# FFN weights transposed inside the latent attention steps, a new order of the FFN, and latent projections of the first half ahead of the last tile

**Profile.** The page is one execution under the profiler, slowest core; times in us unless marked ns, Lnnn a source line. Parts: engine busy times, 40 slices in busy tenths (PEclk is TensorE's granted clock), DMA queues, the critical chain, the costliest instruction groups (busy, mean ns, idle before and its releaser), DMA issues. The chain is left out here.

```text
span 1909.5 us, 46556 instructions
## 1 busy us (share of the span) xinstructions
PE 1813.8 (95%) x16704; PEld 1155.4 (61%) x16704; DVE 1271.3 (67%) x2122; ACT 849.0 (44%) x1824; POOL 676.2 (35%) x702
## 2 busy tenths in 40 slices
PE   3799999999999999996999999999999999899998
PEld 3577767766766776774365555556565555454553
DVE  8566666666566666664377777777777775479874
ACT  5466666666666666664323233232323233241111
POOL 4677777777777777752000000000000000000000
PEclk9899999999999999998999999999999999999999
DMA  4233434443444444331412121211111110010000
GB/s 149 84 112 116 117 118 118 119 124 116 118 120 120 123 120 122 103 84 40 149 45 68 60 59 55 68 60 51 47 49 51 49 40 21 13 65 6 12 11 17
DMA packets 118316, 148.78 MB, mean 78 GB/s; under 512 B 48064, under 2 KB 80448, under 8 KB 118272
## 3 DMA queue, kind: packets, MB, share of 16 engines
q1 hardware_dynamic: 112128, 115.45, 21.0%
q0 software_dynamic: 6144, 32.79, 4.9%
HBM read 106.50 MB, written 35.40 MB: 74 GB/s over the span
## 5 line engine op out<-in xcount | busy, mean ns | idle before, releaser
L1446 DVE CUSTOM_DVE_ANT_0 shift<-scores,maskrow 128x1601 f32<-128x1601 f32 x256 | 467.7, 1827 | 316.5 <-PE scores L1345 316.5
L1490 ACT ACTIVATE probsT<-tring 128x512 f32<-128x512 f32 (+1 forms) x896 | 444.3, 571 | 152.6 <-PE tring L1366 135.8
L1258 POOL TENSOR_SCALAR shift<-shift,negmax 128x1601 f32<-128x1601 f32 x256 | 410.5, 1607 | 202.2 <-DVE negmax L1446 198.2
L508 PE MATMUL rope_ps<-xT,wslot 128*128 128x512 f32 x1024 | 467.7, 600 | 4.7 <-DMA wslot<-in_wq_rope 4.7
L1366 PE MATMUL tring<-ident,shift 128*128 128x128 f32 x3072 | 393.2, 278 | 10.9 <-POOL shift L1258 8.3
L1366 PEld LDWEIGHTS tring<-ident,shift 128*128 128x128 f32 x3072 | 334.6, 141 | 49.4 <-ACT probsT L1490 14.2
L508 PEld LDWEIGHTS rope_ps<-xT,wslot 128*128 128x128 f32 x1024 | 185.0, 190 | 204.0 <-issue 203.9
L489 POOL COPY vpair<-vnat 64x32 f32 (+1 forms) x256 | 53.0, 207 | 670.2 <-PE out_ps L544 616.9
L1345 PE MATMUL scores<-kslot,qslot 96*128 96x512 bf16 (+1 forms) x1024 | 218.7, 336 | 13.4 <-DVE negmax L1446 7.6
L688 ACT ACTIVATE aprobs<-aprobs 128x512 f32<-128x512 f32 x128 | 80.6, 630 | 258.4 <-DVE aprobs L618 258.4
L1380 PE MATMUL opsum<-probsT,vslot 128*17 128x256 f32 x3072 | 185.6, 380 | 0.6 <-issue 0.6
(11 more groups left out here) (152 smaller groups left out, 1947.6 us busy)
## 6 DMA issues: line engine op xcount, KB each, us to landing
kparts_scratch<-kpart POOLq DMA_DIRECT2D x48, 400.2 KB, 4.9
kslot<-kparts_scratch SPq DMA_DIRECT2D x128, 150.1 KB
wslot<-in_wq_rope SPq DMA_DIRECT2D x64, 256.0 KB, 2.6
vslot<-in_ctx_v SPq DMA_DIRECT2D x128, 110.5 KB, 2.2
kfull<-in_ctx_kT POOLq DMA_DIRECT2D x16, 800.5 KB, 8.3
kslot<-kparts_scratch SPq DMA_DIRECT2D x128, 100.1 KB
wdeq_scratch<-wdone SPq DMA_DIRECT2D x28, 256.0 KB, 2.0
wslots<-wdeq_scratch SPq DMA_DIRECT2D x28, 256.0 KB, 3.0
```

Source lines behind the costliest of these rows:

```text
L508: last = nc.tensor.matmul(rope_ps[half][:], wslot[s][:, ch, :], xT[:, ch, half * 512:(half + 1) * 512], start=(ch == 0), stop=(ch == DC - 1))
L1258: g.tensor_scalar(shift[j][:, 0:CTX_LEN], shift[j][:, 0:CTX_LEN], -1.0, negmax[:, j:j + 1], ALU.mult, ALU.add).then_inc(moved, 1)
L1446: v.tensor_tensor_reduce(out=shift[j][:, 0:CTX_LEN], in0=sc_flat[:, 0:CTX_LEN], in1=maskrow[:], scale=-1.0, scalar=3.0e38, op0=ALU.add, op ...
L1490: a.activation(dst, src, ACT.Exp).then_inc(exped, 1)
```

**Starting point.**

| | before |
|---|---|
| median of 3 runs | 1911.98 us (1911.46 to 1912.22) |
| profiled execution, its own time | 1911.09 us |
| span in the trace | 1909.5 us |
| PE busy | 1813.8 us (95%) |
| DVE busy | 1271.3 us (67%) |
| ACT busy | 849.0 us (44%) |

**Reference program.**

```python
x = x + xattn(layernorm(x), ctx_1024, ctx_1024, mask)      # 16 x 64 tokens, 512 wide, context 1601
x = x + attn(layernorm(x), Wq_down, ..., Wo)               # below
x = x + ffn(layernorm(x), W0, bias0, W1, bias1)

def attn(x, ...):                                          # 128 heads of 4, latent 64, rope 64
    c_q, c_kv = x @ Wq_down, x @ Wkv_down
    q_c, k_c, v_c = c_q @ Wq_up, c_kv @ Wk_up, c_kv @ Wv_up
    q_r, k_r = x @ Wq_rope, x @ Wk_rope
    scores = (q_c . k_c + q_r . k_r) / scale
    return (softmax(scores) . v_c) @ Wo

def ffn(X, W0, bias0, W1, bias1):                          # W0 1792 x 512, W1 512 x 1792, bfloat16
    # quant_dequant: fp8 round trip with one scale per row and chunk of 128
    D = gelu(quant_dequant(X) @ quant_dequant(W0).T + bias0)
    return quant_dequant(D) @ quant_dequant(W1).T + bias1
```

**Modification.**

1. Each dequantised piece is transposed on TensorE in the latent step after it is done, in the PSUM buffer of the first head (`tr_ps[0]`), and copied by ScalarE into `wT`, which keeps all 28 pieces. The DRAM scratch of the weights and its transfers are gone, and the FFN transposes no weights. The FFN matmuls read `wT` with strides.
2. The FFN has a new order: heads of tiles 0 to 5 are projected, tile 0 goes up, heads of tiles 6 and 7 are projected, tile 1 goes up. The normalisation runs in three groups (tiles 0-1, 2-5, 6-7), each with its own square root on ScalarE. The last tile's down projection, its additions and its store go in two halves of the columns, and the gelu of the last tile stands ahead of the copies of tile 6.
3. In the latent projections, layer norm, transposes and the projections of the first 512 tokens run before the last tile's cross attention result is added.

```diff
-                "wslots": wslots,
+                "wT": mid.enter_context(nc.sbuf_tensor("wT", [P, PIECES, PIECE * P], F32)),
...
-            i = PAIRS - 1
-            dve.wait_ge(xa_in, 64)
-            link(v.tensor_tensor(heads_of(X[:, i, :]), heads_of(X[:, i, :]), heads_in_order(xa[:]), ALU.add))
-            link(v.bn_stats(bn[:, i, :], X[:, i, :]))
-            layer_norm(nc, dve, link, X, (0, PAIRS), bn, mv, var, std, rstd, newt, var_ready, std_ready, 1, False)
-            for i in range(PAIRS):
+            def normalise(i):
                 if i >= 2:
                     dve.wait_ge(tr_ready, i - 1)
                 v.tensor_scalar(xn[:, i % 2, :], X[:, i, :], mv[:, i, 0:1], rstd[:, i:i + 1],
                                 ALU.subtract, ALU.mult).then_inc(xn_ready, 1)
 
+            layer_norm(nc, dve, link, X, (0, EARLY), bn, mv, var, std, rstd, newt, var_ready, std_ready, 1)
+            for i in range(EARLY - 1):
+                normalise(i)
+            i = EARLY
+            dve.wait_ge(xa_in, 64)
+            link(v.tensor_tensor(heads_of(X[:, i, :]), heads_of(X[:, i, :]), heads_in_order(xa[:]), ALU.add))
+            layer_norm(nc, dve, link, X, (i, i + 1), bn, mv, var, std, rstd, newt, var_ready, std_ready, 2)
+            for i in range(EARLY - 1, PAIRS):
+                normalise(i)
+
...
+            for i in range(EARLY - 1):
+                turn(i)
             pe.wait_ge(w_in, 16 * 7)
-            for q in range(4):
+            for q in proj_order:
+                if q == 1:
+                    for i in range(EARLY - 1, PAIRS):
+                        turn(i)
+                pe.wait_ge(tr_copied, PAIRS if q % 2 else PAIRS // 2)
...
+            def turn_piece(k, q):
+
+                pe.wait_ge(piece_chain, Q_STAGES * k + Q_STAGES)
+                pe.wait_ge(pt_ready[0], q)
+                for j in range(PIECE):
+                    last = nc.tensor.transpose(tr_ps[0][:, j, :], wdone[:, j * P:(j + 1) * P], ident[:])
+                last.then_inc(piece_turned, 1)
+
...
+                if piece_before is not None:
+                    pe.wait_ge(piece_copied, piece_before + 1)
                 if not first and old:
                     turn(q - 1, 0)
                 if new:
                     rope(q, s, 1)
                 if not first and old:
                     turn(q - 1, 1)
+                if piece is not None:
+                    turn_piece(piece, q)
                 if new:
                     score(q, s)
                 if not first and old:
...
+            with pe.Fori(2, PIECES) as k:
+                for s in range(2):
+                    step(PIECE_STEPS * k + TURN_AT + s, s, piece=None if s else k, piece_before=k if s else None)
...
-                        wait_count(dve, piece_stored, 16 * k)
+                        wait_count(dve, piece_turned, k)
...
+            def copy_piece(k):
+                act.wait_ge(piece_turned, k + 1)
+                dst = wT[:, bass.ds(k, 1), :].rearrange("p o (c n) -> p (o c) n", c=PIECE)
+                nc.scalar.copy(dst, tr_ps[0][:]).then_inc(piece_copied, 1)
...
+        EARLY = 6
+        norm_groups = ((0, 2), (2, EARLY), (EARLY, PAIRS))
+        last_halves = (slice(0, DM // 2), slice(DM // 2, DM))
+        w1T = wT[:, W0_PIECES:, :].rearrange("p k n -> p (k n)").rearrange("p (r c n) -> p c r n", c=FC, n=P)
...
+        def project_ps(i):
+
+            return (up_ps + down_ps + down_ps)[i]
...
+            add_heads(0)
+            add_heads(1)
+            norm(0)
+            quantise_x(0)
+            add_heads(2)
+            add_heads(3)
+            quantise_x(1)
+            add_heads(4)
+            add_heads(5)
+            norm(1)
+            quantise_x(LAG)
             dve.wait_ge(b_in, 32)
             add_bias(0)
-            quantise_x(LAG)
             quantise_h(0)
+            for i in range(EARLY, PAIRS):
+                add_heads(i)
+            add_bias(1)
+            norm(2)
             for i in range(PAIRS):
-                if i + 1 < PAIRS:
+                if 1 <= i < PAIRS - 1:
                     add_bias(i + 1)
                 if i + 1 + LAG < PAIRS:
                     quantise_x(i + 1 + LAG)
                 if i >= 1:
-                    finish(i - 1)
+                    finish(i - 1, 0, slice(0, DM))
                 if i + 1 < PAIRS:
                     quantise_h(i + 1)
-            finish(PAIRS - 1)
+            for k, cols in enumerate(last_halves):
+                finish(PAIRS - 1, k, cols)
 
+            def root(group):
+
+                lo, hi = norm_groups[group]
+                act.wait_ge(var_ready, group + 1)
+                nc.scalar.activation(std[:, lo:hi], var[:, lo:hi], ACT.Sqrt).then_inc(std_ready, 1)
...
+                if kind == "h" and g == 0 and PAIRS - LAG <= i < PAIRS - 1:
...
+                nc.scalar.copy(dst, src).then_inc(t_copied, 1)
+                if (kind, i) == ("heads", 3):
+                    root(0)
+                if (kind, i) == ("x", 0):
+                    root(1)
+                if (kind, i) == ("x", LAG - 1):
+                    gelu(0)
+                    root(2)
+                if kind == "h" and g == 0 and i + LAG < PAIRS:
                     gelu(i + 1)
 
...
-                if i >= 4:
-                    pe.wait_ge(wo_added, i - 3)
+                if i >= EARLY:
+                    pe.wait_ge(wo_added, i - 1)
                 for ch in range(DC):
-                    last = nc.tensor.matmul(up_ps[i % 4][:], rowT[:, i % 2, ch, :], wo[:, ch, :],
+                    last = nc.tensor.matmul(project_ps(i)[:], headsT[:, i % 2, ch, :], wo[:, ch, :],
...
+                if i == 0:
+                    pe.wait_ge(wo_added, g + 1)
+                else:
                     pe.wait_ge(up_read, 4 * (i - 1) + g + 1)
                 for ch in range(DC):
-                    last = nc.tensor.matmul(up_ps[g][:, 0:hi - lo], rowT[:, i % 2, ch, :], w0T[:, ch, lo:hi],
+                    last = nc.tensor.matmul(up_ps[g][:, 0:hi - lo], rowT[:, i % 2, ch, :],
+                                            wT[:, lo // P:hi // P, ch * P:(ch + 1) * P],
...
+            def down(i, k, cols):
+
+                if i < 2:
+                    pe.wait_ge(wo_added, EARLY + i + 1)
+                else:
+                    pe.wait_ge(down_read, i + k - 1)
                 for ch in range(FC):
-                    last = nc.tensor.matmul(down_ps[i % 2][:], hT[:, ch, :], w1T[:, ch, :],
+                    last = nc.tensor.matmul(down_ps[(i + k) % 2][:, cols], hT[:, ch, :],
+                                            w1T[:, ch, cols.start // P:cols.stop // P, :],
                                             start=(ch == 0), stop=(ch == FC - 1))
                 last.then_inc(down_ready, 1)
...
-                turn(heads_out[:, i, :], "heads", i, 0)
+            for i in range(EARLY):
+                turn_heads(i)
                 if i >= 1:
                     project(i - 1)
-            project(PAIRS - 1)
-            for k in range(W_FIRST):
-                turn_weights(k)
-            pe.wait_ge(wo_added, PAIRS)
-            for i in range(LAG):
-                turn_x(i)
-                for g in range(len(spans)):
-                    up(i, g)
-            for k in range(W_FIRST, PIECES):
-                turn_weights(k)
+            turn_heads(EARLY)
+            project(EARLY - 1)
+            turn_heads(EARLY + 1)
+            turn_x(0)
+            for g in range(len(spans)):
+                up(0, g)
+                if g == 1:
+                    turn_x(1)
+            project(EARLY)
+            project(EARLY + 1)
+            for g in range(len(spans)):
+                up(1, g)
```

More of the change, by code:

```diff
@@ L40 @@
 PIECE_AT = 2
-W_FIRST = 18
-WSLOTS = 14
+TURN_AT = PIECE_AT + PIECE_STEPS
 Q_STAGES = 9
@@ L102, in build @@
                 t = latent_tensors(nc, c)
-                phase_latent_projections(nc, a, X, ident, xattn, qc_d, kc_d, t)
-                phase_latent_attention(nc, a, ident, qc_d, kc_d, t, heads_out, wdeq, ahead)
-            phase_ffn(nc, a, X, ident, heads_out, wdeq, ahead, out)
+                phase_latent_projections(nc, a, X, ident, xattn, qc_d, kc_d, t, ahead["wT"])
+                phase_latent_attention(nc, a, ident, qc_d, kc_d, t, heads_out, ahead)
+            phase_ffn(nc, a, X, ident, heads_out, ahead, out)
 def quantise_tensors(sb, nch, tag):
@@ L203, in latent_tensors, with phase_latent_projections @@
     }
-def phase_latent_projections(nc, a, X, ident, xattn, qc_d, kc_d, t):
+def phase_latent_projections(nc, a, X, ident, xattn, qc_d, kc_d, t, wT):
     with ExitStack() as c:
@@ L219, in phase_latent_projections @@
         lat = sb("lat", [P, TOK])
-        cstage = [sb(f"cstage{i}", [P, TOK]) for i in range(8)]
+        cstage = [wT[:, 2 * i:2 * i + 2, :].rearrange("p a n -> p (a n)") for i in range(8)]
         bn, mv = sb("bn2", [P, PAIRS, 6]), sb("mv2", [P, PAIRS, 2])
```

(143 more changed lines are left out.)

15 lines of the change are left out of this document (1 added, 14 removed).

**Forecast.** The prediction took TensorE to bound the kernel at all three places, the latent steps, the FFN and the projections. Its terms, +12 - 12 - 3.5 - 1.5 = -5 us, gave 1907 us, between 1901 and 1913.

**Outcome.** The kernel needs nearly the same time, 0.43% less.

| | before | changed |
|---|---|---|
| median | 1912.05 us (6 runs, 1911.46 to 1912.26) | 1903.62 us (6 runs, 1899.89 to 1905.28) |
| profiled execution, its own time | 1911.09 us | 1904.53 us |
| span in the trace | 1909.5 us | 1903.0 us |
| PE busy | 1813.8 us | 1811.9 us |

The ratio is 0.9957 with an interval of 0.9946 to 0.9968: 0.43% faster, 8.4 us.

A forecast was written before the change was run, and what follows sets the result against it.

The forecast's parts named there:

- four terms: Whole kernel: +12 us in the latent steps, -12 in the FFN's first part, -3.5 at the end, -1.5 in the projections.
- The sign: Whole kernel: faster, by -5 us; chances 0.55 for faster by over 0.2%, 0.38 for within 0.2%, 0.07 for slower.
- Twelve microseconds more in the latent steps: Latent steps: 28 pieces, each with four transposes at 0.43 us among matmuls, add 12 us; ScalarE takes the copies aside.
- Twelve microseconds less in the FFN's first part: FFN: tile 2's first up span starts near 1703 us on the old clock instead of 1714.83, 12 us gained.
- the date of tile 0's hidden rows: FFN's first part: by the new order and the old durations, tile 0's hidden rows are ready near 1695 us.
- ScalarE held at the third root: FFN: ScalarE, which keeps its order, holds at the third norm's root before it can copy x of tile 2.
- Three and a half microseconds at the end: FFN's end: gelu of tile 7 ahead of tile 6's copies and the halved last down projection give back about 3.5 us.
- One and a half microseconds in the projections: Latent projections: first transposes start about 1.5 us before 896.78, and the last tile's addition hides under matmuls.

**Why the prediction was right, and where its steps were off.**

The forecast was 1907 us, between 1901 and 1913, from -5 us in four terms. The kernel took 1903.62 us, 8.4 us less than before. The sign and the trade came as forecast, and three of the four terms came within 1 us; the gain in the FFN's first part was larger.

**The main cause of the outcome** is a trade on TensorE, which bounds both stages. The weights' transposes cost the latent steps 12.6 us (697.57 us instead of 684.95 from the first scores to the FFN), and the FFN, without them and in its new order, became 19.6 us shorter (258.40 us instead of 277.97). With each piece's transposes doubled the same stretch of steps grew by another 12.40 us, so the cost is TensorE's time. With the weights moved but the FFN's beginning left in the old order the kernel took 1918.40 us, slower than before, with TensorE idle 9.63 and 6.46 us for VectorE; so the new order is needed. How much the new order would bring with the weights still turned in the FFN was not run.

**Twelve microseconds more in the latent steps: right.** The forecast priced a piece, four transposes among matmuls, at 0.43 us, the distance of two starts in the FFN. The steps show the same 0.43 us; 28 pieces make 12.0 of the 12.6 us. ScalarE's copies and the shared PSUM buffer cost next to nothing: the first set of transposes with its copies cost 12.62 us, a second set without copies 12.40. A piece had cost 0.75 us in the FFN (21 us for 28, paced by ScalarE's copies) and costs 0.43 in the steps.

**Twelve microseconds less in the FFN's first part: mis-sized.** The forecast had tile 2's first up span start near 1703 us in the time of the old trace, instead of 1714.83. The changed FFN starts 13.07 us later than the old one, so the measured 1708.30 us is 1695.23 in that time: 19.6 us gained and not 12. The slow clock after the wait took 2.9 us back, which leaves 16.7. The step that failed is the date of tile 0's hidden rows (the quantised input of its down projection). The forecast had them near 1695 us; VectorE ended them at 1702.02 us, which is 1688.95 in the time of the old trace, 6 us earlier. VectorE began with the addition of tile 1's heads at 1655.24 us, 10.64 us after the FFN's first transposes, and from there to the hidden rows waited for only 2.6 of 46.8 us. The durations that the forecast named came close (5.8 us for quantising x against 5.9, 14.0 for the hidden rows against 13.6, 1.4 for an addition), so the six microseconds lie in what it put between or ahead of them. It doesn't say what that was, so this stays open. From the hidden rows to the up span it had 8 us, and 6.3 passed.

**ScalarE held at the third root: right as a mechanism.** The forecast had ScalarE stand at the root of the last norm before it can copy x of tile 2. TensorE waited 3.58 us for that copy. What was not forecast is the clock: after the wait it was 0.50 and one up span took 6.58 us instead of 3.60. With bias 1 earlier and the root behind the copies both were gone, and the kernel took 1896.89 us. So in the changed kernel's trace this wait and its clock cost 6.2 us. Only the 3.3 us of the wait can be counted on: in another trace of the same FFN code the wait was 3.61 us and the clock stayed at 1.00.

**Three and a half microseconds at the end: 2.8 measured.** The wait of 1.42 us before the last transposes of tile 6 is gone, this tile's down projection takes 12.28 us instead of 13.69, and 3.10 us instead of 3.87 pass from the last matmul to the end. A new wait of 0.42 us for VectorE, ahead of tile 7's transposes, takes a part back. No run tried this part alone.

**One and a half microseconds in the projections: the stage gave it, the kernel kept half.** Up to the first matmul of the up projection (`w_up`) 1.7 us were gained, and 0.75 at the first scores. With the new projections alone the kernel took 1910.05 us against 1911.24, a difference that the interval doesn't tell from none. The forecast took the stage's gain for the kernel's. The stage ends in a wait for the first rope weights (4.67 us before, 4.49 in the changed kernel). The sixteen matmuls behind it started 1.85 us earlier, counted from the cross attention's last transposes, but took 9.78 us instead of 8.68, at a granted clock of 0.72 instead of 0.81.

By stretches of the traces the terms are +12.6, -16.7, -2.8 and -0.75, and with 1.2 us of scatter in the cross attention -6.5 us. That the time landed inside the range owes something to luck: with 19.6 us in place of the forecast's 12 and its other terms as they stood, the sum would have been near 1899 us, below the range. The clock's 2.9 us and about 2 us in the other three terms went the other way.

**What to carry to other kernels.**

Work moved between two stages that the same engine bounds is not hidden; it is worth its price in the old place less its price in the new one. Before such work is taken out, look at which engine's chain it covered: here, without the weights' transposes and in the old order, TensorE stood idle 16 us for VectorE, and only reordering that chain turned the move into a gain. An instruction on an in-order engine that waits for a long chain, however short it is itself, should stand behind the copies for which the bounding engine waits. Here moving such a root, together with an earlier bias addition, took away a wait of 3.3 us, and in the trace 2.9 us of slow clock with it.

**What the runs showed of the hardware.**

- The clock after a short wait was not the same each time. The same FFN code waited 3.58 us in the changed kernel's trace and 3.61 us in that of the kernel with doubled transposes; after the first the granted clock was 0.50 and an up span took 6.58 us, after the second it was 1.00 and the span took 3.70 us. At the FFN's start the first projection took 5.36 us in one and 3.70 in the other. TensorE: Matmul & The Clock Gate of the Trainium skill, Part 1 (The HAM clock gate), says that how many matmuls run at the lower clock at a kernel's start varies from run to run of the same kernel. These two traces show the like inside a kernel. It made 4.5 us between them (258.40 and 253.90 us of FFN), half of the gain measured here.
- TensorE kept the upper level through 14 us of almost nothing but transposes. In the kernel before, while it turned weights from 1665.5 us on and was busy 10.25 of 14.20 us, the granted clock was 1.00:

```profile
1665.50:1679.70 14.20, 10.25 (x74) 7.54 (x72) 12.78 (x37) 9.48 (x19) 0.00 (x0) 1.00 0.72 245
```
